# A graph network's dense attention: the normalised rows, the weighted rows and their exponentials made by ScalarE instead of VectorE

## The chip, the cores and the metric

The kernel runs on one core of one Trainium2 chip, in one launch. The metric is the device time of one execution in microseconds (us), the median of three runs. The engines are TensorE (PE, with its weight loads shown apart as PEld), VectorE (DVE), ScalarE (ACT), GpSimd (POOL) and SyncE (SP), which only issues transfers here.

## The reference

128 graphs of 128 nodes with 128 features each, in float32, go through four residual steps: a graph network over a dense adjacency matrix, a mixture of 4 experts gated by an attention over a list of 524288 edges, a dense graph attention, and a mixture of 8 experts (two of the eight for each node). The change touches the third step and the entry of the fourth:

```python
h = layernorm(x) @ W
s = einsum('bnf,f->bn', h, a1 + a2)
e = leaky_relu(s, 0.2)[:, :, None]
att = softmax(where(adj > 0, e, NEG), axis=2)
x = x + elu(einsum('bij,bjf->bif', att, h))
x = x + moe8(layernorm(x))      # 2 of 8 experts per node, hidden width 256
```

layernorm(x) is (x - mean) / sqrt(var + 1e-5) over the 128 features. elu(h) is h for h > 0 and exp(h) - 1 otherwise.

## The kernel before

The kernel first sorts the edges (VectorE) beside the first graph network, then builds tables, and then `layers` does the rest in one pipelined loop. `layers` works on groups of four graphs (TB = 4; a tile is 128 nodes by 128 features, float32), 32 groups in all. Iteration i of its loop handles four things at once: the edge attention of four blocks b = 4i+2 and the three after it; the 4-expert mixture and the first normalisation of group m = i-2; the end of the dense attention of group t = i-3; and the 8-expert mixture of group f = i-4. Each engine runs its own list of these steps in a fixed order written by hand, and semaphores join the lists. In every second iteration (a scoring iteration, below) VectorE also does `scores` for eight tiles, and at its end `two_best`.

One group's dense attention passes through the engines so (the names are those of the code; one PSUM bank, `b_g`, carries all of it in turn):

- VectorE `norm(m)`: mean and variance of the group's rows, 1/sqrt by three Newton steps (`rsqrt`, lines 99 to 106), and four TENSOR_SCALARs (line 1900) that write the normalised rows `xn`. TensorE `turn_x` transposes them, ScalarE `keep_x` copies them out, TensorE `project` multiplies by W, ScalarE `keep_h` copies h out.
- VectorE `weigh(m)` makes the masked logits and their negated maximum; ScalarE `exp_att` makes the exponentials `att` and their sums `den`; TensorE `turn_att` transposes `att`.
- In the next iteration (the group is now t): ScalarE `keep_att` copies the transpose out, TensorE `apply_att` multiplies it by h into `b_g`, VectorE `elu` divides by the sums and adds the positive part to x, ScalarE `exp_hm` makes the exponential of the negative part, VectorE `norm2` adds it and normalises again (lines 1892 to 1900), TensorE `turn_x2` transposes, ScalarE `keep_x2` copies out, TensorE `logits` makes the 8 gate logits, VectorE `shift` reads them.

VectorE's order in an iteration: `attend(b)`, `expert(0, m, 0)`, `elu(t)`, `expert(0, m, 1)`, `choose(f)`, `expert(0, m, 2)`, `attend(b+1)`, `expert(0, m, 3)`, `bias(0, m)`, `norm2(t)`, `expert(1, f, 0)` and `1`, `attend(b+2)`, `norm(m)`, `expert(1, f, 2)`, `shift(t)`, `expert(1, f, 3)`, `scores` in a scoring iteration, `expert(1, f, 4)`, `attend(b+3)`, `expert(1, f, 5)`, `weigh(m)`, `expert(1, f, 6)` and `7`, `bias(1, f)`, `two_best` in a scoring iteration. `attend` ends with the one-hot tables of the next block (`oht`, line 1790), which TensorE needs for its look-up (line 1501). `expert(n, g, e)` adds one expert's gated rows to x (line 1874).

TensorE's order: `apply_att(t)`, `turn_gates(0, m)`, `attend(b)`, `bias(0, m)`, `expert(f, 0)`, `attend(b+1)`, `expert(f, 1)`, `turn_gates(1, f)`, `expert(f, 2)`, `turn_x2(t)`, `expert(f, 3)`, `logits(t)`, `attend(b+2)`, `expert(f, 4)`, `turn_x(m)`, `bias(1, f)`, `expert(f, 5)`, `project(m)`, `expert(f, 6)`, `attend(b+3)`, `expert(f, 7)`, `turn_att(m)`. Each `expert(f, e)` is `up(e+1)`, the first product of the next expert (line 1524), and then `down(e)` (line 1533). There are two buffers each of `b_z`, `hid` and `b_y`: `up(n)` needs ScalarE's gelu of n-1, and `down(n)` needs VectorE to have added expert n-2 and ScalarE's gelu of n.

ScalarE's order: `keep_att(t)`, `keep_gates(0, m)` (which TensorE's `bias(0, m)` waits for), `exp_hm(t)`, `count(b)`, gelu(1), gelu(2), `keep_gates(1, f)`, `count(b+1)`, gelu(3), `keep_x2(t)`, gelu(4), gelu(5), `keep_x(m)`, `count(b+2)`, gelu(6), `keep_h(m)`, gelu(7), `exp_att(m)`, `exp_logits(t)`, gelu of the next group's expert 0, `count(b+3)`. A gelu is two ACTIVATEs of 128x512 (line 1656), a `count` two of 128x1152 (line 1734). Gelu and Exp need different tables, so a table load stands wherever the list goes from one to the other.

Of the kernel before, what the change touches and what calls it, by code (L numbers as in the profile page):

```python
# [11 lines left out]
ALU = mybir.AluOpType  # L12
# [1205 lines left out]
def layers(nc, adj, sorted_src, sorted_dst, first, table, made, w, keep, out):  # L1218
# [26 lines left out]
    with Scope(nc, "lay") as s:  # L1245
# [57 lines left out]
        hp = s.sb("hp", [P, TB, P])  # L1303
        hm = s.sb("hm", [P, TB, P])
# [47 lines left out]
        adj_used = s.sem("adj_used")  # L1352
        xn_ready = s.sem("xn_ready")
# [9 lines left out]
        hm_ready = s.sem("hm_ready")  # L1363
# [285 lines left out]
        def _(act):  # L1649
# [88 lines left out]
            for i in range(-1, LAST):  # L1738
# [11 lines left out]
                keep_gates(1, f)  # L1750
                count(b + 1)
# [4 lines left out]
                expert(f, 4)  # L1756
                keep_x(m)
# [13 lines left out]
        def _(v):  # L1771
# [118 lines left out]
            def normalise(g):  # L1890
                for j in range(TB):
                    dense.mark(v.bn_stats(stats[:, j, :], x[:, g * TB + j, :]))  # L1892
# [6 lines left out]
                for j in range(TB):  # L1899
                    ins = v.tensor_scalar(xn[:, j, :], x[:, g * TB + j, :], mv[:, j, 0:1], rstd[:, j:j + 1],  # L1900
                                          ALU.subtract, ALU.mult)
                return ins

            def norm(g):
# [4 lines left out]
                normalise(g).then_inc(xn_ready, 1)  # L1909
# [19 lines left out]

            def elu(g):  # L1930
                if not has(g):
                    return
                v.wait_ge(att_ready, g + 1)
                dense.link(v.reciprocal(rden1[:, :], den[:, :]))
                v.wait_ge(out_done, g + 1)
                for j in range(TB):
                    dense.mark(v.tensor_scalar(hp[:, j, :], b_g[:, P * j:P * j + P], rden1[:, j:j + 1], None,  # L1937
                                               ALU.mult))
                dense.wait()
                v.tensor_scalar(hm[:, :, :], hp[:, :, :], 0.0, None, ALU.min).then_inc(hm_ready, 1)  # L1940
                dense.mark(v.scalar_tensor_tensor(out=x[:, of(g), :], in0=hp[:, :, :], scalar=0.0, in1=x[:, of(g), :],
# [42 lines left out]
            for i in range(-1, LAST):  # L1984
# [5 lines left out]
                if has_block(b + 1):  # L1990
                    lows(b + 1, min(TB, tiles - b - 1))
# [104 lines left out]
```

## Time and profile before

| what | value |
|---|---|
| median of three runs | 3633.17 us (3630.29 to 3640.63) |
| the profiled execution's own time | 3636.46 us |
| its span in the trace | 3634.9 us |
| mean granted TensorE clock, share of full speed | 0.848 |
| busy: VectorE, TensorE matmul, ScalarE, GpSimd | 87%, 72%, 48%, 33% |

The span is what the trace covers; about 1.6 us of the execution's own time lie outside it. A timeline row gives the start in us from the span's start, the duration in us, engine, line, operation, output and inputs with their shapes, how often, and in brackets how long the engine had been idle and what ended the idle time. Rows that follow each other on one engine are merged into one row.

### The profile page before, as it was taken

To read this page: it belongs to the slowest core of one execution; us is meant where nothing else is said; L and a number is where in the kernel's file an instruction comes from. 1 tells how busy PE (TensorE), PEld (TensorE's weight loads), DVE (VectorE), ACT (ScalarE), POOL (GpSimd) and SP (SyncE) were. 2 spreads that over 40 slices of the span, in tenths; PEclk is the share of its full clock that TensorE was granted. 3 is DMA by queue.
4 is the path that set the end of the run, shared out by engine and by line. 5 is a ranking of instruction groups with operands and counts; after the bars stand their busy time and mean duration, and the time that the engine had idled before them with its cause. 6 is when DMAs were issued, how large, how long until landed. Compare 5 with 4: busy or idle time off the path is not lost.

```text
span 3634.9 us, 51935 instructions
## 1 busy us (share of the span) xinstructions
PE 2617.9 (72%) x15767; PEld 1958.7 (54%) x15768; DVE 3153.1 (87%) x9861; ACT 1729.8 (48%) x2980; POOL 1202.1 (33%) x1230
## 2 busy tenths in 40 slices
PE   2777787888887876012678777877787778777888
PEld 1555565666665664012456555655565555555666
DVE  7999999999999995347899999999999989999875
ACT  1445454555555552122444554555555455545544
POOL 0000000000000000377765655565556556555100
PEclk7899998999999997555778897888888888888889
DMA  2011111111111101433333333233333233332200
GB/s 90 27 44 35 38 39 35 41 41 36 39 38 47 36 26 56 60 84 89 61 80 68 80 68 79 65 83 68 76 68 80 64 72 76 76 71 60 74 12 10
DMA packets 241391, 208.26 MB, mean 57 GB/s; under 512 B 86460, under 2 KB 174168, under 8 KB 240600
## 3 DMA queue, kind: packets, MB, share of 16 engines
q1 hardware_dynamic: 186984, 188.72, 17.8%
q0 software_dynamic: 37152, 14.34, 4.3%
q10 hardware_dynamic: 16976, 1.89, 0.6%
q8 instruction: 126, 2.06, 0.2%
q14 instruction: 153, 1.25, 0.1%
HBM read 158.15 MB, written 46.67 MB: 56 GB/s over the span
## 4 chain that ended last, share of the span: by engine, by line
DVE 38%; PE 10%; issue 6%; POOL 4%; ACT 1%; DVEq 0%; DMA 0%; POOLq 0%; ACTq 0%
DVE keep_x L1874 8%; PE lay_b_y L1533 4%; DVE lay_oh L929 4%; POOL lay_got L1487 4%; PE lay_b_z L1524 3%; DVE lay_stats L1892 1%; DVE lay_xn L1900 1%; DVE lay_oht L1790 1%; DVE lay_left L942 1%; DVE lay_hp L1937 1%; DVE lay_parts L943 1%; DVE lay_parts L941 1%; DVE lay_parts L944 1%; DVE lay_msg L938 1%; DVE lay_mv L105 1%
## 5 line engine op out<-in xcount | busy, mean ns | idle before, releaser
L1487 POOL DMA_INDIRECT lay_got<-node_table,lay_idx x1152 | 1128.8, 980 | 730.6 <-DVE lay_parts L944 409.8
L1533 PEld LDWEIGHTS lay_b_y<-lay_w,lay_hid 128*128 128x128 f32 x4096 | 557.7, 213 | 273.8 <-issue 263.7
L1533 PE MATMUL lay_b_y<-lay_w,lay_hid 128*128 128x128 f32 x4096 | 562.3, 296 | 110.4 <-DVE keep_x L1874 107.7
L1524 PE MATMUL lay_b_z<-lay_xin,lay_w 128*128 128x512 f32 x1024 | 579.3, 694 | 4.3 <-ACT lay_hid L1656 4.3
L1656 ACT ACTIVATE lay_hid<-lay_b_z,lay_b 128x512 f32<-128x512 f32 x512 | 338.1, 683 | 396.9 <-PE lay_b_z L1524 395.8
L355 POOL TENSOR_TENSOR keep_x<-keep_x,front_b 128x512 f32<-128x512 f32 x32 | 55.4, 1732 | 1291.4 <-ACT front_xn L522 1291.4
L187 DVE TENSOR_TENSOR sort_keys<-sort_keys 128x1024 f32<-128x1024 f32 (+1 forms) x280 | 420.4, 1502 | 5.4
L188 DVE TENSOR_TENSOR sort_keys<-sort_keys 128x1024 f32<-128x1024 f32 (+1 forms) x280 | 422.0, 1507 | 0.0
L1734 ACT ACTIVATE lay_unused<-lay_hub_wide,lay_halves 128x1152 bf16<-128x1152 uint16 x256 | 319.9, 1250 | 99.2 <-DMA lay_hub_wide<-sorted_dst 95.0
L1874 DVE SCALAR_TENSOR_TENSOR keep_x<-lay_b_y,lay_gates,keep_x 128x128 f32<-128x128 f32 x1024 | 287.4, 343 | 87.9 <-PE lay_b_y L1533 79.8
L439 PE MATMUL front_b_h<-front_xt,front_m 128*128 128x512 f32 x512 | 271.3, 664 | 56.3 <-DVE front_hb L674 29.3
L1524 PEld LDWEIGHTS lay_b_z<-lay_xin,lay_w 128*128 128x128 f32 x1024 | 200.3, 217 | 167.2 <-issue 145.2
L395 PE MATMUL front_b_h<-front_w,front_agg_t 128*128 128x512 f32 x256 | 143.5, 688 | 102.1 <-DVE front_hb L674 80.1
L543 ACT ACTIVATE front_act_m<-front_b_h,front_mb 128x512 f32<-128x512 f32 x256 | 172.5, 686 | 91.5 <-PE front_b_h L439 91.1
L458 PEld LDWEIGHTS front_b_turn<-front_m,front_act_m 128*128 128x128 f32 x1536 | 184.2, 192 | 31.6 <-issue 31.6
L929 DVE TENSOR_SCALAR lay_oh<-lay_iota_b,lay_low 128x128 bf16<-128x128 bf16 x1152 | 201.0, 284 | 0.0
L1510 PE MATMUL lay_b_att<-lay_parts,lay_oh 128*128 128x60 bf16 x1152 | 65.7, 209 | 185.7 <-DVE lay_parts L944 185.6
L439 PEld LDWEIGHTS front_b_h<-front_xt,front_m 128*128 128x128 f32 x512 | 95.0, 207 | 182.4 <-ACT front_act_m L543 99.9
L458 PE MATMUL front_b_turn<-front_m,front_act_m 128*128 128x128 f32 x1536 | 187.0, 275 | 0.0
L404 PE MATMUL front_b_ht<-front_diag,front_hb 128*128 128x128 f32 x1024 | 145.5, 305 | 53.5 <-DVE front_diag L684 41.5
L404 PEld LDWEIGHTS front_b_ht<-front_diag,front_hb 128*128 128x128 f32 x1024 | 137.0, 217 | 62.2 <-DVE front_diag L684 46.7
L1597 PE MATMUL lay_b_g<-lay_h,lay_att_t 128*128 128x128 f32 x256 | 65.4, 436 | 141.4 <-ACT lay_att_t L1679 141.4
(330 smaller groups left out, 4673.3 us busy)
## 6 DMA issues: line engine op xcount, KB each, us to landing
lay_wide<-sorted_dst SPq DMA_DIRECT2D x128, 288.0 KB
lay_hub_wide<-sorted_dst SPq DMA_DIRECT2D x128, 288.0 KB, 3.6
made<-front_y SPq DMA_DIRECT2D x128, 256.0 KB, 2.0
lay_y<-made SPq DMA_DIRECT2D x32, 1024.0 KB
lay_got<-node_table,lay_idx POOLq DMA_INDIRECT x1152
front_adj<-in_adj SPq DMA_DIRECT2D x32, 256.0 KB, 3.1
keep_x<-in_x SPq DMA_DIRECT2D x32, 256.0 KB, 3.4
lay_adj<-in_adj SPq DMA_DIRECT2D x32, 256.0 KB, 4.1
```

The source lines that it names most:

```text
L187: me.mark(v.tensor_tensor(o[:, :, 0, :], s[:, :, 0, :], s[:, :, 1, :], ALU.min))
L188: return v.tensor_tensor(o[:, :, 1, :], s[:, :, 0, :], s[:, :, 1, :], ALU.max)
L404: mm = pe.matmul(b_ht[c % 2][:, P * j:P * j + P], hb[:, j, P * c:P * c + P], diag[:, j, :], start=True, stop=True)
L439: pe.matmul(b_h[c][:, :], m1[:, e, P * c:P * c + P], flat(xt[:, :, :]), start=True, stop=True)\
L458: mm = pe.matmul(bank[:, P * j:P * j + P], act_m[n % 2][:, c, P * j:P * j + P], m2[:, e * MK + c, :], start=(c == 0), stop=(c == MK - 1))
L929: ins = v.tensor_scalar(out[:, c, :], iota[:, :], lows[:, c:c + 1], None, ALU.is_equal)
L1487: pool.indirect_dma_start(out=got[:, b % RING, c, :], out_offset=None, in_=table, in_offset=bass.IndirectOffsetOnAxis(ap=idx[:, b % AHEAD, ...
L1524: pe.matmul(b_z[c][:, :], w1[:, e, P * c:P * c + P], flat(xin[g % 2][:, :, :]), start=True, stop=True).then_inc(z_done, 1)
L1533: mm = pe.matmul(b_y[n % 2][:, P * j:P * j + P], hid[n % 2][:, c, P * j:P * j + P], w2[:, e * HK + c, :], start=(c == 0), stop=(c == HK - 1))
L1656: act.activation(hid[n % 2][:, c, :], b_z[c][:, :], ACT.Gelu, bias=b1[:, e * HK + c:e * HK + c + 1]).then_inc(hid_ready, 1)
L1734: act.activation(unused[:, :], hub_wide[:, b % 2, :], ACT.Sign, bias=halves[:, u, b:b + 1], accum_out=signs[:, u, b:b + 1]).then_inc(count ...
L1874: ins = v.scalar_tensor_tensor(out=here, in0=made_here[:, P * j:P * j + P], scalar=gates[n][:, g * TB + j, e:e + 1], in1=here, op0=ALU.mul ...
```

## The change

Three pieces of group work go from VectorE's list to ScalarE's.

- The normalised rows: VectorE's `normalise` now ends with one small operation that makes -mean/sqrt (`nmr`, 128x4). ScalarE's new `normalise` makes xn = x * rstd + nmr with four ACTIVATEs (Identity, scale and bias from columns). The call for `norm2` stands in ScalarE's list behind `keep_gates(1, f)`, that for `norm` behind gelu(5), ahead of `keep_x(m)`.
- The weighted rows: ScalarE's new `halves_of_elu` reads `b_g` and makes h/den - 1 with four ACTIVATEs (Copy, a column as scale, -1 as bias). VectorE's reciprocal moves into `total(t)`, ahead of `attend(b)`.
- The exponentials: the same step makes exp(h/den) straight from `b_g` with four ACTIVATEs, in place of `exp_hm`'s one of 128x512. It stands ahead of `keep_gates(0, m)`, where `exp_hm` stood behind it. VectorE no longer makes the negative part: it adds max(h/den - 1, -1) and min(exp(h/den), 1), whose sum is elu.

```diff
 # ScalarE
-            def exp_hm(g):
-                act.wait_ge(hm_ready, g + 1)
-                act.activation(flat(hm[:, :, :]), flat(hm[:, :, :]), ACT.Exp).then_inc(hm_exp, 1)
+            def normalise(n, g, ready):
+                act.wait_ge(scale_ready, 2 * g + n)
+                for j in range(TB):
+                    ins = act.activation(xn[:, j, :], x[:, g * TB + j, :], ACT.Identity, scale=rstd[:, j:j + 1],
+                                         bias=nmr[:, j:j + 1])
+                ins.then_inc(ready, 1)
+
+            def halves_of_elu(g):
+                act.wait_ge(out_done, g + 1)
+                act.wait_ge(den_ready, g + 1)
+                for j in range(TB):
+                    act.activation(hp[:, j, :], b_g[:, P * j:P * j + P], ACT.Copy, scale=rden1[:, j:j + 1], bias=-1.0)\
+                        .then_inc(hp_ready, 1)
+                for j in range(TB):
+                    ins = act.activation(hm[:, j, :], b_g[:, P * j:P * j + P], ACT.Exp, scale=rden1[:, j:j + 1])
+                ins.then_inc(hm_exp, 1)
...
                 keep_att(t)
+                halves_of_elu(t)
                 keep_gates(0, m)
-                exp_hm(t)
                 count(b)
                 expert(f, 0)
                 expert(f, 1)
                 keep_gates(1, f)
+                normalise(2, t, x2_ready)
                 count(b + 1)
...
                 expert(f, 4)
+                normalise(1, m, xn_ready)
                 keep_x(m)
 # VectorE, normalise
-                for j in range(TB):
-                    ins = v.tensor_scalar(xn[:, j, :], x[:, g * TB + j, :], mv[:, j, 0:1], rstd[:, j:j + 1],
-                                          ALU.subtract, ALU.mult)
-                return ins
+                v.scalar_tensor_tensor(out=nmr[:, :], in0=mv[:, :, 0], scalar=-1.0, in1=rstd[:, :],
+                                       op0=ALU.mult, op1=ALU.mult).then_inc(scale_ready, 1)
 # VectorE, elu and norm2
+            def total(g):
+                v.wait_ge(att_ready, g + 1)
+                v.reciprocal(rden1[:, :], den[:, :]).then_inc(den_ready, 1)
             def elu(g):
-                v.wait_ge(att_ready, g + 1)
-                dense.link(v.reciprocal(rden1[:, :], den[:, :]))
-                v.wait_ge(out_done, g + 1)
-                for j in range(TB):
-                    dense.mark(v.tensor_scalar(hp[:, j, :], b_g[:, P * j:P * j + P], rden1[:, j:j + 1], None,
-                                               ALU.mult))
-                dense.wait()
-                v.tensor_scalar(hm[:, :, :], hp[:, :, :], 0.0, None, ALU.min).then_inc(hm_ready, 1)
-                dense.mark(v.scalar_tensor_tensor(out=x[:, of(g), :], in0=hp[:, :, :], scalar=0.0, in1=x[:, of(g), :],
+                v.wait_ge(hp_ready, TB * g + TB)
+                dense.mark(v.scalar_tensor_tensor(out=x[:, of(g), :], in0=hp[:, :, :], scalar=-1.0, in1=x[:, of(g), :],
                                                   op0=ALU.max, op1=ALU.add))
...
-                dense.link(v.scalar_tensor_tensor(out=x[:, of(g), :], in0=hm[:, :, :], scalar=-1.0, in1=x[:, of(g), :],
-                                                  op0=ALU.add, op1=ALU.add))
-                normalise(g).then_inc(x2_ready, 1)
+                dense.link(v.scalar_tensor_tensor(out=x[:, of(g), :], in0=hm[:, :, :], scalar=1.0, in1=x[:, of(g), :],
+                                                  op0=ALU.min, op1=ALU.add))
+                normalise(g)
...
+                total(t)
                 attend(b)
```

## Rows read from the trace of the kernel before

**Rows 1.** The page, part 1: busy us, share of the span, instructions, by engine.

```profile
PE 2617.9 (72%) x15767; PEld 1958.7 (54%) x15768; DVE 3153.1 (87%) x9861; ACT 1729.8 (48%) x2980; POOL 1202.1 (33%) x1230
```

**Rows 2.** Windows: busy us and instructions by engine, clock, DMA share, GB/s.

```profile
2248.05:2305.26 57.21, 43.80 (x292) 33.08 (x292) 51.48 (x211) 32.58 (x54) 35.31 (x36) 0.88 0.35 79
2305.26:2370.72 65.46, 48.56 (x292) 36.19 (x292) 60.95 (x253) 30.58 (x53) 35.32 (x36) 0.84 0.29 68
...
3414.00:3635.00 221.00, 188.19 (x1047) 139.51 (x1047) 150.46 (x585) 101.25 (x161) 0.00 (x0) 0.90 0.07 22
1516.00:1758.00 242.00, 44.57 (x413) 36.31 (x414) 142.88 (x613) 57.02 (x101) 178.68 (x192) 0.50 0.38 84
1758.00:3414.00 1656.00, 1270.42 (x7886) 951.49 (x7885) 1511.59 (x6233) 850.82 (x1414) 952.08 (x970) 0.84 0.32 73
```

**Rows 3.** Waits of VectorE, 1830 to 3390 us: us in total, times, longest us.

```profile
DVE keep_x L1874 <- PE lay_b_y L1533: 33.3, 25, 2.0
```

**Rows 4.** Timeline of VectorE around `elu`, iterations from 2248 and 2305 us.

```profile
2253.83 0.17 DVE L1934 RECIPROCAL lay_rden<-lay_den 128x4 f32<-128x4 f32 x1
2254.04 1.13 DVE L1937 TENSOR_SCALAR lay_hp<-lay_b_g,lay_rden 128x128 f32<-128x128 f32 x4
2255.20 0.43 DVE L1940 TENSOR_SCALAR lay_hm<-lay_hp 128x512 f32<-128x512 f32 x1
2255.54 0.68 DVE L1941 SCALAR_TENSOR_TENSOR keep_x<-lay_hp,keep_x 128x512 f32<-128x512 f32 x1
...
2311.05 0.17 DVE L1934 RECIPROCAL lay_rden<-lay_den 128x4 f32<-128x4 f32 x1
```

**Rows 5.** Timeline of VectorE, end of `norm2` and of the iteration.

```profile
2272.70 1.11 DVE L1900 TENSOR_SCALAR lay_xn<-keep_x,lay_mv,lay_rstd 128x128 f32<-128x128 f32 x4
2273.73 2.37 DVE L1874 SCALAR_TENSOR_TENSOR keep_x<-lay_b_y,lay_gates,keep_x 128x128 f32<-128x128 f32 x8
...
2303.11 1.13 DVE L1874 SCALAR_TENSOR_TENSOR keep_x<-lay_b_y,lay_gates,keep_x 128x128 f32<-128x128 f32 x4 [1.86 <-PE lay_b_y L1533]
```

**Rows 6.** Timeline of ScalarE, the first graph network and the iteration from 2248 us.

```profile
1214.71 1.65 ACT L522 ACTIVATE front_xn<-keep_x,front_nmr,front_rstd 128x128 f32<-128x128 f32 x4 [0.57 <-DVE front_nmr L660]
...
2254.55 0.59 ACT L1673 ACTIVATE lay_gate_t<-lay_b_b 4x512 f32<-4x512 f32 x1 [3.02 <-PE lay_b_b L1555]
2255.15 1.28 ACT L1685 ACT_TABLE_LOAD   x1
2256.45 0.63 ACT L1685 ACTIVATE lay_hm<-lay_hm 128x512 f32<-128x512 f32 x1
...
2273.67 0.59 ACT L1673 ACTIVATE lay_gate_t<-lay_b_b 8x512 f32<-8x512 f32 x1 [2.23 <-PE lay_b_b L1555]
...
2276.78 1.24 ACT L1656 ACTIVATE lay_hid<-lay_b_z,lay_b 128x512 f32<-128x512 f32 x2
...
2300.64 0.39 ACT L1712 ACTIVATE lay_att<-lay_lg,lay_negmax 128x128 f32<-128x128 f32 x1
```

**Rows 7.** Timeline of TensorE, iterations from 2248 and 2305 us.

```profile
2251.58 2.08 PE L1597 MATMUL lay_b_g<-lay_h,lay_att_t 128*128 128x128 f32 x8 [5.25 <-ACT lay_att_t L1679]
...
2255.37 1.15 PE L1563 MATMUL lay_b_b<-lay_b,lay_gate_t 4*128 4x128 f32 x8
...
2264.16 0.43 PE L1510 MATMUL lay_b_att<-lay_parts,lay_oh 128*128 128x60 bf16 x9 [3.94 <-DVE lay_parts L944]
2266.40 0.70 PE L1501 MATMUL lay_b_att<-keep_far_parts,lay_oht 128*128 128x12 bf16 x9 [1.81 <-DVE lay_oht L1790]
...
2277.50 1.98 PE L1524 MATMUL lay_b_z<-lay_xin,lay_w 128*128 128x512 f32 x4
...
2286.88 2.02 PE L1533 MATMUL lay_b_y<-lay_w,lay_hid 128*128 128x128 f32 x16 [2.21 <-DVE keep_x L1874]
...
2307.74 2.07 PE L1597 MATMUL lay_b_g<-lay_h,lay_att_t 128*128 128x128 f32 x8 [4.40 <-ACT lay_att_t L1679]
...
2313.53 3.40 PE L1524 MATMUL lay_b_z<-lay_xin,lay_w 128*128 128x512 f32 x4
```

More of the change, by code:

```diff
@@ L1303, in layers @@
         hp = s.sb("hp", [P, TB, P])
+        nmr = s.sb("nmr", [P, TB])
         hm = s.sb("hm", [P, TB, P])
@@ L1352, in layers @@
         adj_used = s.sem("adj_used")
+        scale_ready = s.sem("scale_ready")
+        den_ready = s.sem("den_ready")
         xn_ready = s.sem("xn_ready")
@@ L1362, in layers @@
         out_done = s.sem("out_done")
-        hm_ready = s.sem("hm_ready")
+        hp_ready = s.sem("hp_ready")
         hm_exp = s.sem("hm_exp")
@@ L1679, in keep_att @@
                 act.activation(flat(att_t[:, :, :]), b_g[:, :], ACT.Copy).then_inc(att_t_ready, 1)
-            def exp_hm(g):
+            def normalise(n, g, ready):
                 if not has(g):
                     return
-                act.wait_ge(hm_ready, g + 1)
-                act.activation(flat(hm[:, :, :]), flat(hm[:, :, :]), ACT.Exp).then_inc(hm_exp, 1)
+                act.wait_ge(scale_ready, 2 * g + n)
[4 more added lines that the diff above has]
+            def halves_of_elu(g):
+                if not has(g):
+                    return
+                act.wait_ge(out_done, g + 1)
[6 more added lines that the diff above has]
+                ins.then_inc(hm_exp, 1)
             def keep_x2(g):
@@ L1908, in norm @@
                 after(v, x2_turned, g)
-                normalise(g).then_inc(xn_ready, 1)
+                normalise(g)
             def weigh(g):
@@ L1928, in weigh @@
                 v.tensor_reduce(negmax[:, :], lg[:, :, :], AX.X, ALU.max, negate=True).then_inc(max_ready, 1)
+            def total(g):
+                if not has(g):
+                    return
+                v.wait_ge(att_ready, g + 1)
+                v.reciprocal(rden1[:, :], den[:, :]).then_inc(den_ready, 1)
             def elu(g):
@@ L1948, in norm2 @@
                 v.wait_ge(hm_exp, g + 1)
-                dense.link(v.scalar_tensor_tensor(out=x[:, of(g), :], in0=hm[:, :, :], scalar=-1.0, in1=x[:, of(g), :],
-                                                  op0=ALU.add, op1=ALU.add))
-                normalise(g).then_inc(x2_ready, 1)
+                dense.link(v.scalar_tensor_tensor(out=x[:, of(g), :], in0=hm[:, :, :], scalar=1.0, in1=x[:, of(g), :],
+                                                  op0=ALU.min, op1=ALU.add))
+                normalise(g)
             def shift(g):
```

## The prediction

> **What bounds the kernel now.** I read the page first. VectorE is busy for 87% of the span, more than any other engine [rows 1]; but this is a mean over stages, so the windows come next. They show three parts of `layers`. Up to about 1758 us GpSimd is busy for 178.7 of 242 us with its gathers and VectorE for 142.9: the gathers set the pace, and little saved on VectorE counts. From 1758 to 3414 us VectorE is busy for 1511.6 of 1656 us (91%), GpSimd for 952. After 3414 us TensorE is the busiest, 188.2 of 221 us against VectorE's 150.5 [rows 2]. The change acts in all three, and pays in the middle one if anywhere.
>
> In the middle the two kinds of iteration take 57.21 us (plain) and 65.46 us (scoring), 122.67 us a pair, so 1656 / 122.67 = 13.5 pairs [rows 2]. The waits then say how far VectorE sets the pace: in 1560 us it waits for TensorE 25 times, 33.3 us in all [rows 3]. That is some 2.6 us for each plain iteration, and its largest piece (1.86 us) stands before the last expert [rows 5]. So a scoring iteration is VectorE's from end to end, while the last third of a plain one is already TensorE's. This split decides the sum.
>
> **What VectorE is spared.** In `elu` the reciprocal starts at 2253.83, the four products at 2254.04, the minimum at 2255.20 and the add at 2255.54 [rows 4]. Products and minimum go: 1.50 us from start to start. The reciprocal (0.20 us to the next start) moves ahead of `attend(b)`, where nothing waits behind it to finish, about 0.1 us. So the spared time is 1.6 us. In a normalisation the four TENSOR_SCALARs take 1.03 us from start to start (2272.70 to 2273.73) [rows 5]; in their place comes one 128x4 operation, some 0.1 us by the reciprocal's 0.17 with its overlap [rows 4]. That is 0.92 us, twice. In all 3.45 us an iteration; the add and the minimum-and-add keep their shapes, and so their price.
>
> **What ScalarE gets.** Four Identity ACTIVATEs of 128x128 with two column operands took 1.65 us in the first graph network [rows 6], so each `normalise` is taken at 1.65 us. No row has a 128x128 ACTIVATE from PSUM with one column. Bounds: the exponentials of the attention, one column and an accumulator, start 0.39 us apart, so four take at most 1.6 us; one 128x512 copy from PSUM, without per-tile columns, took 0.59 us [rows 6], the floor. I take 1.4 us, nearer to the first, since its shape is the same. ScalarE then gets 2 x 1.65 + 2 x 1.4 - 0.63 = 5.5 us an iteration beside its 31 to 33 us of 57 to 65 [rows 2, 6]. As a share this is nothing; what costs is the place in its list.
>
> **Place 1, `elu` waits for ScalarE.** In the plain iteration `apply_att` ends at 2251.58 + 2.08 = 2253.66 [rows 7]. The four copies then end at about 2255.1, and VectorE, which comes at 2253.9, waits 1.2 us. The add starts at 2255.1 instead of 2255.54: 0.45 us gained of 1.6 (between 0.2 and 1.2 by the bounds above). In the scoring iteration `apply_att` ends at 2309.81 [rows 7], the copies at 2311.25; VectorE would come at 2311.15 [rows 4]. It gains 1.45 us. The difference is that VectorE reaches a scoring iteration late, after its 1.86 us wait. `total` itself has no wait to fear: `apply_att` needs `att` long before.
>
> **Place 2, `keep_gates(0, m)` stands behind `halves_of_elu`.** It started at 2254.55; now it follows the copies, the table load and the exponentials: 2253.7 + 1.4 + 1.3 + 1.4 = 2257.8, and TensorE's `bias(0, m)` starts at 2258.4 instead of 2255.37, 3.0 us late [rows 6, 7]. Queued behind it on TensorE are `up(1)`, `down(0)` and `attend(b+1)`. The cover is TensorE's wait for VectorE there: 3.94 + 1.81 us in the plain iteration [rows 7]. VectorE's own 0.45 us come off that. I cost it at nothing; without cover it is 3.0 us. The table load used to run while ScalarE waited; here it is in the chain, and its row shows 1.28 us with the next ACTIVATE 0.02 us behind it (2255.15 to 2256.45) [rows 6]. The Trainium skill (ScalarE: Activation LUTs, What ACT_TABLE_LOAD costs) counts a drain of about 1.38 us more to each switch, 2.66 us in all. By that figure the bias would be an estimated 4.4 us late, and with the lower clock at `up(1)` (1.4 us, below) it would pass the cover by 0.5 us in each plain iteration: 7 us less gained, 3582 us. The sum goes by the trace's 1.30 us.
>
> **Place 3, gelu(3) stands behind `normalise(2, t)`.** ScalarE ends `keep_gates(1, f)` at 2274.26; then come 1.65 us that were not there, so gelu(3) starts at 2278.4 instead of 2276.78 [rows 6]. `up(4)` needs its first half, 0.65 us later, and started at 2277.50, directly on it [rows 7]. TensorE is 1.6 us late. Its cover is the 2.21 us it waited at `down(4)` for VectorE's `expert(1, f, 2)` [rows 7]. But VectorE now comes there 1.84 us sooner (both normalisations). So TensorE can be only 2.21 - 1.6 = 0.6 us sooner, not 1.84, and from there to the end of a plain iteration TensorE is the one VectorE waits for.
>
> **Place 4, `turn_x(m)` waits for `normalise(1, m)`.** Gelu(5) ends about 0.65 us after `up(5)`, the normalisation 1.65 us later, 2.3 us in all, against `down(4)`'s 2.02 us [rows 6, 7]: 0.3 us late on the same TensorE chain.
>
> **The sum.** Scoring iteration: 1.45 + 0.92 + 0.92 = 3.3 us; its late part has `scores` on VectorE, for which a scoring iteration is 8.2 us longer [rows 2], and that covers TensorE. Plain iteration: 0.45 + 0.6 - 0.3, about 0.8 us. A pair gains 4.1 us, 13.5 pairs 55 us. The last scoring iteration, from 3414 us, has the same `elu` and norms: 3 us. After it TensorE sets the pace; places 2 and 3 delay it, VectorE's earlier norms help it: 0. Start of the loop: 0. So about 58 us off the profiled execution: 3636.5 - 58 = 3578. That execution lies 3.3 us above the median; 3633.2 - 58 = 3575 us. The three runs before spread over 10 us; about 0.3% (11 us) is what a measurement can tell from no change.
>
> **The rivals.**
>
> *All of it comes through* (0.15). If TensorE runs the stretch after `bias` at its higher clock because its idle time is broken up, it gains what places 3 and 4 cost. The rows show both levels of price: four products of line 1524 took 3.40 us after one idle time and 1.98 us later [rows 7]. Then a plain iteration gains up to 3.0 us too: 13.5 x (3.3 + 3.0) = 85, with the last scoring iteration and the first and last plain ones 91, about 3542 us. Against it: place 1 in plain iterations is ScalarE's chain, which no clock of TensorE but `apply_att` shortens.
>
> *TensorE falls behind in both kinds* (0.15). `bias` and `up(1)` come after a fresh idle time and may run at the lower clock, 1.4 us more for `up(1)` by the same pair of rows; with the 3.0 us, and 0.8 us more for `bias` (1.15 x 3.40 / 1.98 = 1.97 us, an estimate from these rows), that is 5.2 us, and the cover of 5.3 us is used up; what places 3 and 4 cost then comes off VectorE's gain. Then both kinds gain about 1 us, the 0.8 of a plain iteration: 27 x 1 = 27, about 3606 us.
>
> *Slower* (0.04). The moved work does not leave the chain that ends last, it only changes hands: ScalarE's four rows (1.65 us) for VectorE's four (1.11 us) [rows 5, 6], and the delays of places 2 to 4 (3.0 + 1.6 + 0.3 = 4.9 us) fall on TensorE in full. It decides if TensorE's waits for VectorE in an iteration (3.94 + 1.81 + 2.21 = 8.0 us in the plain one [rows 7]), which leave 3.1 us after that, are passed: three products like line 1524's at the lower clock (3 x 1.42 = 4.3 us) do it. Then an iteration loses 1.2 us: 27 x 1.2 = 32, about 3665 us. The Trainium skill (ScalarE: Activation LUTs, Rules for kernel authors) speaks for this side: it says to use VectorE and not ScalarE for adds and multiplies. [...]
>
> *No measurable change* (0.06): the gain of the scoring iterations (13.5 x 3.3 = 45) is eaten by plain ones that lose 3 us each, from place 2 without cover: about 3630 us.
>
> **Chances and range.** My forecast, 3575 us, has 0.60; its own range is 3555 to 3598 (a plain iteration between 0 and 2.1 us, a scoring one between 2.6 and 3.4 us, by the bounds of places 1 and 3). For 8 in 10 the range reaches to both neighbours: 3540 to 3608. Faster by over 0.3%: 0.60 + 0.15 + 0.15 = 0.90; within: 0.06; slower: 0.04.
>
> **What the profile after would show.** VectorE without lines for `xn`, `hp` and the minimum, and less busy by some 110 us (32 x (2 x 1.11 + 1.13 + 0.43) - 64 x 0.17); in plain iterations a new wait of VectorE for ScalarE's copies, near 1.2 us, and none in scoring ones; TensorE's `bias(0, m)` waiting some 3 us for ScalarE, and its waits at `attend(b+1)` shorter; its wait at `down(4)` gone in both kinds, and a longer wait of VectorE at expert 4 or 7 in plain iterations; scoring iterations near 62.2 us and plain ones near 56.4 us. The forecast is wrong if plain iterations shrink as much as scoring ones (TensorE is not their bound), if scoring iterations shrink by less than 2.6 us, or if TensorE waits for ScalarE at `up` for longer than 1.6 us.

## The result and the profile after

The changed kernel takes 3550.0 us (median of 8 runs, 3545.5 to 3554.7) against 3638.7 us before (8 runs beside them), a ratio of 0.9762 with a 95% interval of 0.9749 to 0.9776. That is 88.7 us faster. 58 us were forecast, so the time lies inside the range and the size of the gain was missed by a third. The profiled execution has a span of 3544.3 us against 3634.9 before, 90.6 us less; the accounts below are made on these two.

The page of the changed kernel, part 1 (busy us, share, instructions), answers to [rows 1]. VectorE is busy for 106.4 us less (110 forecast), ScalarE for 152 us more, and TensorE for 44.7 us less, although its instructions are the same 15767.

```profile
PE 2573.2 (73%) x15767; PEld 1912.3 (54%) x15768; DVE 3046.7 (86%) x9509; ACT 1881.8 (53%) x3460; POOL 1223.7 (35%) x1230
```

The windows answer to [rows 2], with stretches cut at the same points of the program: a plain and a scoring iteration, then the middle.

```profile
2339.13:2394.80 55.67, 44.89 (x292) 33.72 (x292) 48.29 (x202) 37.50 (x69) 35.38 (x36) 0.88 0.36 81
2394.80:2456.75 61.95, 47.35 (x292) 34.49 (x292) 57.51 (x244) 35.38 (x68) 36.50 (x36) 0.89 0.32 72
1749.70:3333.00 1583.30, 1238.55 (x7892) 916.11 (x7892) 1426.77 (x5952) 985.33 (x1834) 975.30 (x977) 0.87 0.33 76
```

The pair is 117.6 us here against 122.67. TensorE's granted clock rose from 0.84 to 0.87 in the middle; the scoring iterations bring that (0.84 to 0.89), while the plain one has 0.88 before and after.

The split by kind of iteration is read most steadily from one point that every iteration has, VectorE's `negmax` reduction. Here are three of them in a row, a plain and then a scoring interval, before the change (first fence) and after it.

```profile
1997.90 0.69 DVE L1928 TENSOR_REDUCE lay_negmax<-lay_lg 128x4 f32<-128x512 f32 x1
...
2054.18 0.69 DVE L1928 TENSOR_REDUCE lay_negmax<-lay_lg 128x4 f32<-128x512 f32 x1
...
2120.57 0.69 DVE L1928 TENSOR_REDUCE lay_negmax<-lay_lg 128x4 f32<-128x512 f32 x1
```

```profile
1982.17 0.69 DVE L1949 TENSOR_REDUCE lay_negmax<-lay_lg 128x4 f32<-128x512 f32 x1
...
2036.33 0.69 DVE L1949 TENSOR_REDUCE lay_negmax<-lay_lg 128x4 f32<-128x512 f32 x1
...
2099.32 0.69 DVE L1949 TENSOR_REDUCE lay_negmax<-lay_lg 128x4 f32<-128x512 f32 x1
```

Plain: 56.3 to 54.2 us. Scoring: 66.4 to 63.0 us. Over the 13 pairs of the middle the plain intervals after the change lie between 54.1 and 54.8 us, mean 54.3, and the scoring ones at 62.7 to 63.6. So a scoring iteration gains 3.4 us (forecast 3.3) and a plain one 2.0 us (forecast 0.8). From here on "a plain interval" is this one. TensorE is busy for 42.3 us of it on the mean, 41.4 before; its 44.7 us less stand in the scoring intervals (49.3 us each, 52.8 before) and the tail. So the plain iterations did not gain by less work of TensorE.

The whole 90.6 us by the same marks: 6.9 up to the third `negmax` (1808.5 to 1801.6 us), 74.6 in the 13 pairs behind it (1600.1 to 1525.5 us), 9.2 from there to the end. Of the 74.6, 4.2 us stand only in the profile of before, two of whose plain intervals were 57.4 and 59.4 us instead of 56.3.

Now the four places. The waits of VectorE and TensorE after the change, 1830 to 3300 us (us in total, times, longest), answer to [rows 3]:

```profile
DVE keep_x L1896 <- PE lay_b_y L1536: 35.9, 27, 2.0
DVE keep_x L1962 <- ACT lay_hp L1701: 9.7, 10, 1.3
```

```profile
PE lay_b_b L1566 <- ACT lay_gate_t L1676: 58.6, 25, 2.5
PE lay_b_z L1527 <- ACT lay_hid L1659: 31.4, 25, 1.3
...
PE lay_b_g L1576 <- ACT lay_xn L1690: 4.6, 22, 0.2
```

VectorE's new wait for ScalarE's copies (place 1) comes 10 times, in plain iterations alone, 0.97 us on the mean. TensorE's `bias(0, m)` waits 2.3 us for the gates in each iteration (place 2), `up(4)` 1.26 us for gelu(3) (place 3), `turn_x` 0.2 us (place 4).

The timeline of ScalarE in the plain iteration from 2460 us (interval 54.4 us; start, us, idle time ahead in brackets) answers to [rows 6]:

```profile
2462.23 1.14 ACT L1701 ACTIVATE lay_hp<-lay_b_g,lay_rden 128x128 f32<-128x128 f32 x4 [2.17 <-PE lay_b_g L1600]
2463.39 1.28 ACT L1704 ACT_TABLE_LOAD   x1
2464.69 1.14 ACT L1704 ACTIVATE lay_hm<-lay_b_g,lay_rden 128x128 f32<-128x128 f32 x4
...
2479.11 0.59 ACT L1676 ACTIVATE lay_gate_t<-lay_b_b 8x512 f32<-8x512 f32 x1 [1.53 <-PE lay_b_b L1558]
2480.83 1.65 ACT L1690 ACTIVATE lay_xn<-keep_x,lay_nmr,lay_rstd 128x128 f32<-128x128 f32 x4 [1.14 <-DVE lay_nmr L1922]
```

Four copies from PSUM take 1.14 us (1.4 had been taken), four normalised rows 1.65 us, as forecast. The table load ends 0.02 us ahead of the exponential. `normalise(2, t)` starts 1.14 us after `keep_gates(1, f)` has ended, when VectorE's `nmr` comes.

VectorE's `elu` add in that iteration and in the scoring one behind it answers to [rows 4]. In the plain one it waits 0.96 us and starts 0.12 us after the copies end (2463.37). In the scoring one it comes later than they do (2517.62) and waits for nothing.

```profile
2463.49 0.69 DVE L1962 SCALAR_TENSOR_TENSOR keep_x<-lay_hp,keep_x 128x512 f32<-128x512 f32 x1 [0.96 <-ACT lay_hp L1701]
...
2517.73 0.69 DVE L1962 SCALAR_TENSOR_TENSOR keep_x<-lay_hp,keep_x 128x512 f32<-128x512 f32 x1
```

TensorE answers to [rows 7]. First four rows of the kernel before, `up(1)`, `down(0)`, `up(2)` and `down(1)` of the iteration from 2248 us:

```profile
2256.45 1.98 PE L1524 MATMUL lay_b_z<-lay_xin,lay_w 128*128 128x512 f32 x4
2258.28 1.95 PE L1533 MATMUL lay_b_y<-lay_w,lay_hid 128*128 128x128 f32 x16
...
2266.96 3.76 PE L1524 MATMUL lay_b_z<-lay_xin,lay_w 128*128 128x512 f32 x4
2270.51 2.68 PE L1533 MATMUL lay_b_y<-lay_w,lay_hid 128*128 128x128 f32 x16
```

Then the plain iteration after the change: `apply_att`, `bias`, the same four groups, `up(4)` and `down(4)`.

```profile
2460.12 2.08 PE L1600 MATMUL lay_b_g<-lay_h,lay_att_t 128*128 128x128 f32 x8 [5.25 <-ACT lay_att_t L1682]
...
2466.33 2.07 PE L1566 MATMUL lay_b_b<-lay_b,lay_gate_t 4*128 4x128 f32 x8 [2.35 <-ACT lay_gate_t L1676]
2468.33 3.78 PE L1527 MATMUL lay_b_z<-lay_xin,lay_w 128*128 128x512 f32 x4
2471.90 2.10 PE L1536 MATMUL lay_b_y<-lay_w,lay_hid 128*128 128x128 f32 x16
...
2474.89 1.96 PE L1527 MATMUL lay_b_z<-lay_xin,lay_w 128*128 128x512 f32 x4
2476.69 1.95 PE L1536 MATMUL lay_b_y<-lay_w,lay_hid 128*128 128x128 f32 x16
...
2485.73 1.98 PE L1527 MATMUL lay_b_z<-lay_xin,lay_w 128*128 128x512 f32 x4 [1.27 <-ACT lay_hid L1659]
...
2492.99 2.02 PE L1536 MATMUL lay_b_y<-lay_w,lay_hid 128*128 128x128 f32 x16
```

The bias is late, and the idle time of 3.94 and 1.81 us at `attend(b+1)` is gone here (in all, 26.4 us of 116.3 are left between 1830 and 3300 us). The lower clock is not gone; it has moved. Before the change `up(1)` ran at the higher of the two clock levels (2.4 GHz) in 11 of the 13 plain iterations, and `up(2)` and `down(1)` behind the idle time at the lower one (1.2 GHz) for most of their time: the granted clock is 0.58 over the two (2266.96 to 2273.03 us). Now `up(1)` is slow in all 13 (3.6 to 3.8 us), with `bias` and part of `down(0)`, and `up(2)` and `down(1)` take 1.96 and 1.95 us, at a granted clock of 1.00. Slow products cost nothing in their new place: `bias` starts 2.4 us later after `apply_att` than before, and it, `up(1)` and `down(0)` take 2.9 us longer, which together lies in the 5.75 us that TensorE used to wait for VectorE.

`down(4)` starts 32.9 us after `apply_att` starts, 35.3 us before the change (2286.88 less 2251.58), so 2.4 us sooner; the forecast had 0.45 + 0.6, about 1.05.

The plain iteration from 2342 us differs from the others: place 1's wait is 1.33 us there, and `down(4)` waits 0.43 us for VectorE. The expectations of runs 7 and 8 quote these two numbers, which no other of the 13 plain iterations shows.

### The profile page after: what moved, and what is told of

It reads as the page before. It is cut to its first block, busy times and chain, and to the rows that moved or that the text cites. A ratio compares the mean times of both kernels' runs of the same rounds, so it can differ in the third digit from the quotient of the medians.

```text
span 3544.3 us, 52092 instructions
## 1 busy us (share of the span) xinstructions
PE 2573.2 (73%) x15767; PEld 1912.3 (54%) x15768; DVE 3046.7 (86%) x9509; ACT 1881.8 (53%) x3460; POOL 1223.7 (35%) x1230
## 3 DMA queue, kind: packets, MB, share of 16 engines
q14 instruction: 154, 1.26, 0.1%
## 4 chain that ended last, share of the span: by engine, by line
DVE 29%; PE 13%; issue 6%; ACT 5%; POOL 4%; DVEq 0%; DMA 0%; ACTq 0%; POOLq 0%
DVE keep_x L1896 6%; PE lay_b_z L1527 5%; PE lay_b_y L1536 4%; POOL lay_got L1490 4%; DVE lay_oh L929 3%; ACT lay_xn L1690 1%; DVE lay_stats L1915 1%; ACT lay_unused L1754 1%; ACT lay_hid L1659 1%; DVE lay_oht L1812 1%; DVE lay_left L942 1%; DVE lay_parts L943 1%; DVE lay_parts L941 1%; DVE lay_parts L944 1%; PE lay_b_g L1600 1%
## 5 line engine op out<-in xcount | busy, mean ns | idle before, releaser
L1490 POOL DMA_INDIRECT lay_got<-node_table,lay_idx x1152 | 1150.0, 998 | 633.5 <-issue 324.1
L1536 PEld LDWEIGHTS lay_b_y<-lay_w,lay_hid 128*128 128x128 f32 x4096 | 522.1, 201 | 231.3 <-issue 205.1
L1527 PE MATMUL lay_b_z<-lay_xin,lay_w 128*128 128x512 f32 x1024 | 563.6, 678 | 38.3 <-ACT lay_hid L1659 38.3
L1536 PE MATMUL lay_b_y<-lay_w,lay_hid 128*128 128x128 f32 x4096 | 529.1, 285 | 67.4 <-DVE keep_x L1896 64.8
L355 POOL TENSOR_TENSOR keep_x<-keep_x,front_b 128x512 f32<-128x512 f32 x32 | 55.7, 1742 | 1286.4 <-ACT front_xn L522 1286.4
L439 PE MATMUL front_b_h<-front_xt,front_m 128*128 128x512 f32 x512 | 271.0, 663 | 56.3 <-DVE front_hb L674 29.3
L404 PE MATMUL front_b_ht<-front_diag,front_hb 128*128 128x128 f32 x1024 | 144.8, 304 | 53.8 <-DVE front_diag L684 40.9
L1513 PE MATMUL lay_b_att<-lay_parts,lay_oh 128*128 128x60 bf16 x1152 | 64.9, 208 | 123.3 <-DVE lay_parts L944 123.3
```

The source lines that it names most:

```text
L404: mm = pe.matmul(b_ht[c % 2][:, P * j:P * j + P], hb[:, j, P * c:P * c + P], diag[:, j, :], start=True, stop=True)
L439: pe.matmul(b_h[c][:, :], m1[:, e, P * c:P * c + P], flat(xt[:, :, :]), start=True, stop=True)\
L1490: pool.indirect_dma_start(out=got[:, b % RING, c, :], out_offset=None, in_=table, in_offset=bass.IndirectOffsetOnAxis(ap=idx[:, b % AHEAD, ...
L1527: pe.matmul(b_z[c][:, :], w1[:, e, P * c:P * c + P], flat(xin[g % 2][:, :, :]), start=True, stop=True).then_inc(z_done, 1)
L1536: mm = pe.matmul(b_y[n % 2][:, P * j:P * j + P], hid[n % 2][:, c, P * j:P * j + P], w2[:, e * HK + c, :], start=(c == 0), stop=(c == HK - 1))
```

## The experiments

Two theories were set against each other for the plain iteration's missing 1.2 us. **A, the clock:** place 2 fills TensorE's idle time, TensorE has its higher clock at `up(2)` and `down(1)`, and so isn't late any more. **B, the delays:** the clock has no part; the delays on ScalarE's list (places 1 to 4) were charged too high. Each kernel ran in 5 rounds beside the kernel before. The code cuts are shortened; where spare products are added, the wait that keeps them off a bank in use is left out.

**1. The normalised rows alone.** `elu` and `exp_hm` stay as before the change. ScalarE's list, against the kernel before:

```
                 keep_gates(1, f)
+                normalise(2, t, x2_ready)
                 count(b + 1)
                 ...
                 expert(f, 4)
+                normalise(1, m, xn_ready)
                 keep_x(m)
```

> Of the change only the normalised rows go to ScalarE; the weighted rows, the minimum and exp_hm stay as before. Theory A (clock): the plain iteration gains because TensorE no longer idles at attend(b+1), so that up(2) and down(1) behind it run at the higher clock (3.9 us instead of 6.4). Here the idle time stays, so a scoring iteration gains 1.8 us (from 66.4 to 64.6), a plain one only 0.3 to 0.6 (from 56.3 to about 55.9): some 31 us in all, ratio 0.991. Theory B (the delays of ScalarE's list were charged too high, the clock has no part in it): the plain iteration gains 1.8 us as well (54.5), some 52 us in all, ratio 0.985.

3585.1 us, ratio 0.9858 (0.9840 to 0.9876). By the whole time that is B (0.985, against A's 0.991). Scoring intervals are 64.7 us, plain ones 54.8 to 56.4, mean 55.2, between the two theories (55.9 and 54.5). `up(2)` still follows an idle time (1.81 us here) and starts at the lower clock, as this timeline of TensorE shows, but `down(1)` is fast again in most iterations, which A had not expected; in the one iteration where both were slow throughout (3.76 and 3.14 us), the plain interval was 56.4 us, no gain at all.

```profile
2013.13 3.50 PE L1526 MATMUL lay_b_z<-lay_xin,lay_w 128*128 128x512 f32 x4
2016.46 1.95 PE L1535 MATMUL lay_b_y<-lay_w,lay_hid 128*128 128x128 f32 x16
```

**2. The weighted rows and exponentials alone.** The normalised rows stay on VectorE.

```
-                normalise(2, t, x2_ready)
-                normalise(1, m, xn_ready)
```

> Of the change only the weighted rows and their exponentials go to ScalarE; the normalised rows stay on VectorE. Both theories: a scoring iteration gains 1.5 us (64.9), a plain one 0.2 (56.1), since VectorE waits for the copies there: 24 us, ratio 0.993. They part on the sum with the rows-only kernel: by A the two parts give some 55 us, well under the 88 of the whole change; by B they add up to near 80.

3623.3 us, ratio 0.9959 (0.9946 to 0.9973). 0.993 was expected of both theories. Scoring intervals are 64.9 us as expected, but the plain ones, of which 56.1 was expected, fall into three groups, near 55.7, 57.2 and 60.4 us, mean 57.6: longer than before the change. (The profile is of the longest of the eight executions, 3630.9 us.) The two halves alone gain 1.42% and 0.41%, together 1.83% or 66 us, between A's 55 and B's 80, against the change's 2.38%: something is gained only by both together. The timeline of TensorE in a plain iteration of 60.4 us shows what: it idles 2.53 us ahead of `down(4)`, and the products behind run at the lower clock, on the part where VectorE waits for them.

```profile
2044.86 2.70 PE L1536 MATMUL lay_b_y<-lay_w,lay_hid 128*128 128x128 f32 x16 [2.53 <-DVE keep_x L1884]
...
2050.34 3.78 PE L1527 MATMUL lay_b_z<-lay_xin,lay_w 128*128 128x512 f32 x4
```

**3. Place 2 undone.** The exponentials move behind `keep_gates(0, m)`, so that the bias isn't late.

```
                 for j in range(TB): act.activation(hp[:, j, :], b_g..., ACT.Copy, ...)
-                for j in range(TB): act.activation(hm[:, j, :], b_g..., ACT.Exp, ...)
             keep_gates(0, m)
+            exps_of_elu(t)
```

> The whole change, but the four exponentials stand behind keep_gates(0, m), so TensorE's bias is late by under 1 us instead of 3 and TensorE idles at attend(b+1) again. A: up(2) and down(1) are back at the lower clock, 2.5 us longer, of which 0.9 us reaches VectorE in a plain iteration (55.2 against 54.3 after the change), 13 us in all: ratio 0.980. B: a delay less, so the same time as the change or less: ratio 0.976 or below, plain iteration 54.3 or below.

3552.1 us, ratio 0.9766 (0.9748 to 0.9784): the same as the change, which spoke for B. The mean hides what the single iterations show. The idle time at `attend(b+1)` comes back in full only in some of them. Two plain iterations of this one run, TensorE's `apply_att`, `up(2)`, `down(1)` and `down(4)`:

```profile
2223.68 2.07 PE L1600 MATMUL lay_b_g<-lay_h,lay_att_t 128*128 128x128 f32 x8 [5.26 <-ACT lay_att_t L1682]
...
2238.46 1.96 PE L1527 MATMUL lay_b_z<-lay_xin,lay_w 128*128 128x512 f32 x4
2240.26 1.95 PE L1536 MATMUL lay_b_y<-lay_w,lay_hid 128*128 128x128 f32 x16
...
2256.56 2.02 PE L1536 MATMUL lay_b_y<-lay_w,lay_hid 128*128 128x128 f32 x16
...
2694.00 2.08 PE L1600 MATMUL lay_b_g<-lay_h,lay_att_t 128*128 128x128 f32 x8 [5.25 <-ACT lay_att_t L1682]
...
2708.78 3.76 PE L1527 MATMUL lay_b_z<-lay_xin,lay_w 128*128 128x512 f32 x4
2712.34 3.00 PE L1536 MATMUL lay_b_y<-lay_w,lay_hid 128*128 128x128 f32 x16
...
2728.20 1.95 PE L1536 MATMUL lay_b_y<-lay_w,lay_hid 128*128 128x128 f32 x16
```

The first belongs to an interval of 54.1 us, the second to one of 55.7; `down(4)` starts 32.9 and 34.2 us after `apply_att`. Of the 13, three have both groups slow: 55.4, 55.5 and 55.7 us, a gain of 0.6 to 0.9 against 56.3, which is the forecast's 0.8. With `up(2)` slow and `down(1)` wholly or partly fast it is 54.3 to 54.8, with both fast 54.1 twice and 54.8 once.

**4. As 3, with the idle time filled.** Six spare products of TensorE ahead of `attend(b+1)` and six behind its sums, into a bank that holds nothing; their result isn't used.

```
             def attend(b, u=0, fill=0):
+                for _ in range(fill): pe.matmul(b_y[(u + 1) % 2][:, 0:P], ident, ident)
                 ...sums...
+                for _ in range(fill): pe.matmul(b_y[(u + 1) % 2][:, 0:P], ident, ident)
                 look_up(b + 1)
```

> As the kernel with the exponentials behind keep_gates, but in each iteration TensorE fills its idle time at attend(b+1) with twelve products of 128x128 whose results nobody reads (six ahead of the sums, six ahead of the look-up). A: up(2) and down(1) run at the higher clock again and the plain iteration is back at 54.3 us or below: ratio 0.976. B: nothing is gained, or the added products cost: ratio as without them or higher.

3553.5 us, ratio 0.9769 (0.9752 to 0.9786), the same time. The plain intervals are 54.1 to 54.7, mean 54.3 instead of 54.7, and none is at 55 any more; 13 times 0.4 us is what such a measurement can hardly tell. Inconclusive on the whole time; in the single intervals it is A.

**5. As 1, with the same spare products.**

> Only the normalised rows on ScalarE, with six spare products of TensorE ahead of attend(b+1) and six behind its sums in every iteration (an addition that computes nothing that is used). If the granted clock of TensorE is what cost the rows-only kernel its plain iteration (up(2) and down(1) at 3.8 and 3.1 us): these two take 2.0 us each, VectorE's saving of 1.84 us per plain iteration comes through, 55.2 us becomes 54.5 to 54.7, 13 times 0.6 is 8 us, 3577 us, ratio 0.983. If the clock there has no part: plain stays 55.2 us, ratio 0.986.

3578.8 us, ratio 0.9843 (0.9828 to 0.9858). `up(2)` and `down(1)` take 1.96 and 1.95 us in every plain iteration, and the intervals are 54.7 to 55.0 instead of 54.8 to 56.4. By the intervals A is nearer (54.5 to 54.7 expected); the ratios of 1 and 5 overlap.

**6. As 2, with six spare products ahead of `down(4)`.**

```
                 up(n + 1)
+                if e == 4:
+                    for _ in range(6): pe.matmul(b_b[:, 0:P], ident, ident)
                 down(g, e)
```

> Only the weighted rows and their exponentials on ScalarE, with six spare products of TensorE between up(5) and down(4), where it idled for VectorE (an addition that computes nothing that is used). If the fall of the granted clock behind that idle time is what made the plain iterations 57 to 60 us long: all of them come to 55.7 us, 13 times 1.9 is 25 us, 3598 us, ratio 0.989, and the two halves then add to about the whole change. If not: 57.6 us on the mean, ratio 0.996.

3603.4 us, ratio 0.9912 (0.9898 to 0.9925) against 0.9959 (0.9946 to 0.9973) without: 17 us by the ratios, by products that compute nothing. All plain intervals come to 55.7 to 56.1 us. TensorE's timeline, to be set against that of run 2 (L1551 are the six spare products, 12 records):

```profile
2035.93 1.50 PE L1551 MATMUL lay_b_b<-lay_ident 128*128 128x128 f32 x12
2038.61 2.02 PE L1536 MATMUL lay_b_y<-lay_w,lay_hid 128*128 128x128 f32 x16 [1.18 <-DVE keep_x L1888]
...
2042.09 1.98 PE L1527 MATMUL lay_b_z<-lay_xin,lay_w 128*128 128x512 f32 x4
```

The wait for VectorE is still there and the products behind it stay at 1.98 us. With the clock held up, the halves add: 1.57% in 5 and 0.88% in 6 make 2.45%, against 2.38% for the change.

**7. Place 1 undone.** ScalarE's last `count` moves behind `keep_gates(0, m)` of the next iteration, so that `keep_att`, `apply_att` and the copies come 2.6 us sooner.

```
                 keep_gates(0, m)
+                count(b - 1)
                 count(b)
                 ...
                 expert(f, 7)
-                count(b + 3)
```

> The change, with ScalarE's count(b+3) moved from the end of its iteration behind keep_gates(0, m) of the next, so that keep_att and apply_att run 2.6 us sooner and VectorE's 1.33 us wait for the weighted rows goes. If VectorE's list sets all of the plain iteration: 54.36 becomes 53.0 to 53.1 us, 13 times 1.3 is 17 us, 3533 us, ratio 0.9715. If TensorE's unbroken products from up(4) behind gelu(3) on set its end: only the 0.43 us come through for which down(4) still waited for VectorE, 53.9 us, 6 us in all, ratio 0.975.

3542.5 us, ratio 0.9739 (0.9725 to 0.9753). VectorE's wait for the copies is gone from the list, and the plain intervals are 53.1 to 54.2, mean 53.3: place 1's wait, 0.97 us on the mean, was on the path. By the intervals that is 13 x 1.0 = 13 us, nearer to the first alternative, by the ratios 8 us, nearer to the second. VectorE's list does not set all of the plain iteration: it still waits for TensorE 25 times, 34.3 us in all (33.3 before the change). In the two profiles the third `negmax` is 7 us later (1808.9 against 1801.6) and the tail 3 us longer. The first `negmax` fell anywhere between 1691.3 and 1699.7 us in the profiles of all the kernels here; what moves it was not tried.

**8. Place 3 undone.** `count(b+1)` moves behind gelu(4).

```
                 normalise(2, t, x2_ready)
-                count(b + 1)
                 expert(f, 2); keep_x2(t); expert(f, 3)
+                count(b + 1)
```

> The change, with ScalarE's count(b+1) moved from behind normalise(2, t) to behind gelu(4), so that gelu(3) begins 2.6 us sooner and up(4) need not wait its 1.27 us. If that wait is on the path that sets the plain iteration (as the forecast had it): 54.36 becomes 53.1 us, 17 us in all, ratio 0.9715. If VectorE, whose add down(4) waits for, sets it: down(4) waits 1.7 us in place of 0.43, plain stays 54.3 us, ratio 0.976.

3547.5 us, ratio 0.9756 (0.9742 to 0.9770): not to be told from the change. `up(4)` waits no longer, and `down(4)` now waits 1.6 us for VectorE; `apply_att` and `down(4)` of a plain iteration:

```profile
2462.72 2.08 PE L1600 MATMUL lay_b_g<-lay_h,lay_att_t 128*128 128x128 f32 x8 [5.14 <-ACT lay_att_t L1682]
...
2495.67 2.02 PE L1536 MATMUL lay_b_y<-lay_w,lay_hid 128*128 128x128 f32 x16 [1.62 <-DVE keep_x L1896]
```

`down(4)` starts 32.9 us after `apply_att`, as in the change. So VectorE's add sets it in both, and the 1.27 us for which `up(4)` waits in the change cost nothing. The plain intervals are 53.7 to 54.2 and once 56.1, typically 53.8, 0.5 us less than the change. Most of that comes at place 4: `turn_x` follows `down(4)` by 1.86 us (at 2497.53) instead of 2.22 us (2492.99 to 2495.21), as its wait for `normalise(1, m)` is gone.

**9. Both counts moved.**

> The change with both of ScalarE's counts moved, count(b+3) behind keep_gates(0, m) of the next iteration and count(b+1) behind gelu(4). The first alone took plain iterations from 54.4 to 53.1 us, the second alone to 53.8 us. If VectorE's list is the whole bound once its wait for the weighted rows is gone: 52.8 to 53.1 us, no more than 4 us below the first alone, ratio 0.973. If the place where gelu(3) is late counts by itself, as the forecast had it: 1.2 us less again, 51.9 us, 3527 us, ratio 0.970.

3533.1 us, ratio 0.9731 (0.9714 to 0.9748), the lowest time of the study, though its interval overlaps that of run 7. Plain intervals 52.7 to 53.2 us, mean 52.9, as the first alternative said. The 3.45 us that VectorE is spared leave 56.3 - 3.45 = 52.85 us, so with both counts moved all of it comes through. VectorE's list sets the plain iteration up to the add that `down(4)` waits for; from there to the end it is TensorE, as before the change, and VectorE waits for it as long:

```profile
DVE keep_x L1896 <- PE lay_b_y L1536: 31.9, 24, 1.9
```

**10 and 11. The clock taken away and given back.** As 3, with 16 spare products ahead of `apply_att`. These bring `bias` to the higher clock in all 13 plain iterations and `up(1)` in 9, so TensorE is done sooner and idles again at `attend(b+1)`. Run 11 adds the spare products of 4.

```
             def apply_att(g, u=0):
+                for _ in range(16): pe.matmul(b_y[u % 2][:, 0:P], ident, ident)
                 pe.wait_ge(att_t_ready, g + 1)
```

> The change with the exponentials behind keep_gates(0, m), and 16 spare products of TensorE ahead of apply_att (an addition that computes nothing that is used), so that bias and up(1) run at the higher clock and TensorE idles again for over 5 us at attend(b+1), as before the change. Both theories give 0.9 us for a shorter apply_att. If the clock after that idle time is what the forecast's 0.8 us for a plain iteration hung on: up(2) takes 3.8 us and down(1) 2.5 to 3 us in nearly all, and plain iterations are 54.6 us or more (55.5 us less 0.9). If the clock has no part: 53.2 us, the same as with the idle time filled.

> As the run with the early products, and with six spare products ahead of attend(b+1) and six behind its sums, so that this idle time is filled too. Both theories: up(2) and down(1) at 2.0 us each, plain iterations 53.2 us. By the clock theory that is 1.4 us under the run without them, 13 times 1.4 is 18 us, 0.5% in the ratio; by the other the two runs take the same time.

Run 10: 3549.3 us, ratio 0.9770 (0.9754 to 0.9786). Run 11: 3543.1 us, 0.9754 (0.9738 to 0.9770). The intervals of the ratios overlap. TensorE in a plain iteration of run 10, of 55.0 us, and in the same one of run 11, of 53.3 us:

```profile
2234.76 0.63 PE L1513 MATMUL lay_b_att<-lay_parts,lay_oh 128*128 128x60 bf16 x9 [3.50 <-DVE lay_parts L944]
2237.01 0.70 PE L1504 MATMUL lay_b_att<-keep_far_parts,lay_oht 128*128 128x12 bf16 x9 [1.61 <-DVE lay_oht L1822]
2237.57 3.76 PE L1527 MATMUL lay_b_z<-lay_xin,lay_w 128*128 128x512 f32 x4
2241.12 3.10 PE L1536 MATMUL lay_b_y<-lay_w,lay_hid 128*128 128x128 f32 x16
```

```profile
2239.68 1.96 PE L1536 MATMUL lay_b_z<-lay_xin,lay_w 128*128 128x512 f32 x4
2241.48 1.95 PE L1545 MATMUL lay_b_y<-lay_w,lay_hid 128*128 128x128 f32 x16
```

In run 10 the five plain intervals with both groups slow are 54.9 to 55.0 us, the other eight, with `down(1)` wholly or partly fast, 53.6 to 54.3; A had expected both slow in nearly all. In run 11 all thirteen are 53.3 to 53.7, where 53.2 was expected. Against the same iterations of run 11 the clock at `up(2)` and `down(1)` is worth 1.3 to 1.7 us once both are slow. The granted clock over the two is 0.54 in the iteration shown of run 10 and 1.00 in that of run 11.

So A is shown in the single iterations (runs 3, 10 and 11). The whole times show the clock's price clear of noise in one pair only, runs 2 and 6; those of runs 1 and 3 were what B had said, since the slow groups come back in few iterations.

## Why the prediction was right, and where it was not

**What bounds the kernel:** right. The gain is in the middle, and scoring iterations are VectorE's: 3.4 us, forecast 3.3.

**What VectorE is spared and what ScalarE gets:** right within 4 us in 110; the copies came out at 1.14 us per four, inside the bounds of 0.6 and 1.6 us, and ScalarE got 152 us more instead of 32 x 5.5 = 176. The table load cost 1.28 us with the next ACTIVATE 0.02 us behind it (2463.39 and 2464.69), so the drain of 1.38 us that the Trainium skill (ScalarE: Activation LUTs, What ACT_TABLE_LOAD costs) counts to a switch doesn't show on ScalarE's list here. The sum went by the trace, rightly.

**Place 1:** right. 0.97 us of wait on the mean (1.2 forecast, with copies of 1.4 us instead of 1.14), in plain iterations alone; run 7 shows that it is on the path.

**Place 2:** half right. Bias is late by 2.4 us (3.0 forecast), and is covered. But "I cost it at nothing" left out two things. Behind the new wait TensorE runs `bias`, `up(1)` and part of `down(0)` at the lower clock, 2.9 us more, as the rival "TensorE falls behind in both kinds" had it; that the cover of 5.75 us holds both was not reckoned. And the cover was itself idle time behind which `up(2)` and `down(1)` ran at the lower clock; they now take 1.8 and 0.7 us less.

**Place 3 is the step that failed:** "So TensorE can be only 2.21 - 1.6 = 0.6 us sooner". It let `normalise(2, t)` start behind `keep_gates(1, f)` at the time of before (2274.26, 22.7 us after `apply_att`), and so kept `up(2)` and `down(1)` at their price of before (3.76 and 2.7 us). At that price the step holds: in the three plain iterations of run 3 with both slow, `down(4)` starts 33.9 to 34.2 us after `apply_att`, 1.1 to 1.4 us sooner than the 35.3 of before (0.45 + 0.6 forecast), and the intervals gain 0.6 to 0.9 us, 0.8 forecast. At the higher clock `keep_gates(1, f)` ends 19.6 us after `apply_att`, `normalise(2, t)` waits for VectorE's scale instead, and `down(4)` starts 2.4 us sooner than before, as soon as VectorE's add lets it. The second half of the step was right: from `down(4)` on TensorE is the one VectorE waits for, though no longer than before (35.9 against 33.3 us), where a longer wait was to be a sign. So the plain iteration gained 2.0 us instead of 0.8; over 13 that is some 16 us.

This is the mechanism of the rival "All of it comes through", which had 0.15, from `up(2)` on; right behind `bias` its higher clock did not come. Its 3.0 us per plain iteration did not come, because place 1 stayed, as the text on it said; run 7 without place 1 has them (56.3 to 53.3).

**Place 4:** a wait of 0.2 us, 0.36 us from start to start (run 8), 0.3 forecast. With it the plain iteration adds up: 2.4 - 0.36 is about the 2.0 us measured.

**The rest of the miss:** 32.6 us are missing in all (90.6 less 58). Besides the 16 us: 4 us are long intervals of the profile of before, 5 us the first iterations (6.9 instead of the 2 of half a pair), 6 us the tail (9.2 instead of 3), and 13 x 0.1 us the scoring iterations. In the head 5 us are one interval, the second (57.1 to 52.1 us), which is 51.9 to 53.1 in the other runs with the whole change too; its cause wasn't tried. Of the tail, 3 us is one interval of 47.4 us before and 44.4 after. In the other runs it lies anywhere between 43.8 (run 5) and 47.0 (run 4); that part isn't shown to be the change's.

**"Slower":** it did not come. The Trainium skill (ScalarE: Activation LUTs, Rules for kernel authors) says to use VectorE for adds and multiplies, and the trace agrees on the single instruction: four rows take 1.65 us on ScalarE and 1.11 us on VectorE. The kernel is 2.4% faster all the same: ScalarE was busy for 48% of the span, VectorE for 87%.

## What to carry to other kernels

Where the bound alternates between two engines, read each kind of iteration for itself, and price TensorE's groups by the clock they will have after the change, not by the row of before: a delay that fills idle time, and moves the lower clock to where it is covered, can cost nothing. A mean over iterations that fall into groups hides the mechanism; a table of one interval per iteration, beside the length of one group of products, showed it in a run whose total said nothing. Look at all iterations of a kind before one is taken as the example: the one from 2342 us showed waits that the other twelve don't have.

When work moves to an engine with time to spare, its place in that engine's list is what costs: moving two counts that no engine waited for gave back another 0.3% of the time before.

## What the runs showed of the hardware

Waits of 2.5 us at `down(4)` (run 2) and of 3.3 to 3.5 and 1.6 to 1.8 us at `attend(b+1)` (runs 3 and 10) were followed by products at 3.8 us instead of 2.0. Spare products whose result is thrown away made a kernel faster by 17 us (run 6). The Trainium skill (TensorE: Matmul & The Clock Gate, HAM oscillation) describes a matmul kernel in which TensorE waits for a transfer at each step of the loop and starts the next step at the lower clock, and advises to order the loop so that TensorE's clock stays up. The traces here agree in that the slow groups stand behind such waits, with 3.78 against 1.98 us for the same four products.

The same idle time did not always have the same end: in run 2 a wait of 2.52 or 2.53 us ahead of `down(4)` was followed by a slow `up(6)` (3.78 us) in the iterations of 60.4 us and not in one of 55.7. And early products that sped up `bias` and `up(1)` slowed `up(2)` (run 10). Which of them decides is left open here.
